# Cross-attention pair kernel: output halves earlier in the step, attention products in 64x64 tiles, softmax in PSUM, small work moved to ScalarE, y blocks behind x

## The chip, the cores and the metric
The kernel runs on one core of a Trainium2 chip. The metric is the device time of that core in microseconds (us), the median of the runs. The profile shows one execution: its span runs from the first instruction to the last.

## What is computed
32 batches; `x` and `ctx` are (32, 128, 1024) in float32, channels by positions, 8 heads of 16 channels. Cut to what matters:

```python
# first layer, both directions, rgb = x, geo = ctx, as (positions, channels)
attn = softmax((q.T @ k) * scale)          # 16 x 16 for each head, over channels
res  = (v @ attn) @ proj.T                 # once with q of x, k and v of ctx; once the other way
x1   = (rgb + res_p2r).T + (geo + res_r2p).T
# second layer: q, k from ctx, v from x1
scores = einsum('bhdl,bhel->bhde', q, k) / sqrt(E)
out    = einsum('bhde,bhel->bhdl', softmax(scores), v)
o      = Wo @ out + bo + x1
y      = (o - mean(o)) * rsqrt(var(o) + eps) * gn_w + gn_b   # mean, var over channels and positions
```

The attention is over channels, so all scores of a batch follow from two 128x128 products over the positions (x against ctx, ctx against ctx) and the sums of ctx. The whole of both layers is then one 128x256 matrix for each batch, applied to x and ctx, and a shift for each channel.

## The kernel before
The batches go in pairs, 16 of them. A step (h, u) has up to three parts, for three consecutive pairs: **front** loads and transposes pair p and makes its gram, **middle** turns the gram of pair p-1 into its matrix, **back** applies the matrix of pair p-2 and normalises. `steps` calls step (0,0) with front alone, (0,1) with front and middle, then 14 with all three in a loop, one with middle and back, one with back. Each engine runs its own `step`, an order written out by hand, and waits on counting semaphores. The batches of a pair are b = 0, 1; there are four slots for data (`raw`, `xy_hi`, `xy_lo`, `t`, `res`).

- **Front.** SyncE (SP) loads x and ctx to `raw`, and ctx once more in 32x32-ready blocks to `y_blocks` (`load_blocks`, four DMAs of 128 KB). TensorE transposes x in two groups of four (`x_transpose`, L297, into `tpx`), ScalarE copies them to `t` (L492), VectorE transposes the y blocks itself (L654). `gram_chunks` (L320) makes eight products of 128x257 for a batch in `gacc`; the last column is the sums. `gram_out` (ScalarE, L519) empties `gacc`. For the output products ScalarE splits x and y into a high part (`split_high`, L528), GpSimd makes the low part in four pieces (`split_low`, L911).
- **Middle.** `u_products` (L364, L367), copied by ScalarE (L497) and VectorE (`u3_out`, L755); `keys_times_sums` (VectorE, L735); `scores` (L377 to L392), 32x32 blocks of two heads by column tiles in `mid0`, six in each 32-row block. `shift_scores` adds a mask (L763), finds and subtracts the maximum; ScalarE takes the exponential (L501); `softmax_out` sums and inverts, and the weights go to the diagonal blocks of `attn`, one block of rows by VectorE (L785), three by GpSimd (L899). `z_products` (L402) multiplies each of the six 128x128 `attn` with a weight matrix; ScalarE copies (L505, L506); `m_products` (L408 to L413); VectorE adds the identity (L794, L802); `pq_products` (L422); ScalarE and VectorE split the result in `pq_hi` (L510) and `pq_lo` (L658).
- **Back.** `out_half` (L340 to L345): six products of 512 columns for half a batch, in one of two banks `oacc`; ScalarE copies it to `res` (L535), VectorE takes statistics (L665), `half_moments` and `partition_moments` (L689); TensorE spreads the moments over the channels (`group_moments`, L352, tile `stat`); `moments_out`, `neg_variance` and `variance` on VectorE; `deviation` on GpSimd (L918) gives `rstd`; `norm_scale` on VectorE (L721, L724); `normalise` on ScalarE (L549); then SP stores.

TensorE's instructions for a float32 product count double in the profile: four products are eight instructions. The products of `out_half` have fp32r operands and count once. The order of TensorE around the change:

```python
if middle: scores(p - 1)
if front and middle: gram_chunks(h, u, 0, 0, 4)
if back and (front or middle): out_half(h - 1, u, 1, 0)
if front and middle: x_transpose(h, u, 1, 0); gram_chunks(h, u, 0, 4, 6)
if middle: z_products(p - 1)
if back and (front or middle): out_half(h - 1, u, 1, 1)
```

## Time and profile before

| | us |
|---|---|
| three runs | 375.89 (median), 373.75, 376.85 |
| the profiled execution | 376.88 |
| its span | 375.1 |
| TensorE busy | 347.5 (93% of the span) |
| VectorE busy | 263.1 (70%) |
| GpSimd busy | 215.2 (57%) |
| ScalarE busy | 214.0 (57%) |
| granted TensorE clock, mean | 0.982 |
| moved by DMA | 67.29 MB, mean 179 GB/s |

A busy share is a mean over all stages, so it says which engine to look at first, not what a wait costs. A timeline row gives start, length, engine, line, operation, output and inputs with their shapes, the count of instructions, and in brackets the idle time before it with what ended it. TensorE's instructions overlap: the difference of two starts is what a group costs, its length is longer. Positions in the text are us from the start of the span.

### The profile page before, as it was taken

Reading aid. Unit: us, or ns where it says so; the run is one execution under the profiler, and the core shown is the slowest. Engines: PE = TensorE matmul, PEld = TensorE weight load, DVE = VectorE, ACT = ScalarE, POOL = GpSimd, SP = SyncE. Lnnn points to the kernel's source line nnn. Section 1 sums busy time; section 2 is a strip of 40 time slices with the busy share of each in tenths; the row PEclk is TensorE's granted clock in tenths of the full one; section 3 lists DMA queues with packets and bytes.
Section 4 is the critical chain, followed back from the end, with each engine's and each line's share of the span. In section 5 each row is a group of like instructions: output and inputs, shape, how many; then the busy total and the mean of one; then the engine's idle time right before and its main releaser. Section 6 shows DMA issues by size and latency. Waiting matters only on the chain.

```text
span 375.1 us, 7768 instructions
## 1 busy us (share of the span) xinstructions
PE 347.5 (93%) x2422; PEld 296.1 (79%) x2422; DVE 263.1 (70%) x653; ACT 214.0 (57%) x333; POOL 215.2 (57%) x323
## 2 busy tenths in 40 slices
PE   6887699999999999999999999999999999999772
PEld 3775588888888888888888888888888888888651
DVE  1365247777779686877779686877779686876474
ACT  2365236666566566666566566756666566766212
POOL 0099507676483837676583837576583837576001
PEclk9999879999999999999999999999999999999898
DMA  7653854664656566575746556565656564202022
GB/s 264 231 171 101 286 173 140 209 218 160 213 203 195 208 181 219 198 219 162 260 163 197 192 185 231 182 221 170 247 166 195 196 186 181 112 0 112 2 113 112
DMA packets 30250, 67.29 MB, mean 179 GB/s; under 512 B 2336, under 2 KB 17824, under 8 KB 30240
## 3 DMA queue, kind: packets, MB, share of 16 engines
q1 hardware_dynamic: 30240, 67.17, 53.9%
q8 instruction: 5, 0.08, 0.1%
q14 instruction: 5, 0.04, 0.0%
HBM read 50.39 MB, written 16.78 MB: 179 GB/s over the span
## 4 chain that ended last, share of the span: by engine, by line
PE 84%; DMA 4%; POOL 3%; DVE 3%; ACT 3%; issue 2%; SPq 0%; POOLq 0%
PE gacc L320 29%; PE oacc L340 8%; PE oacc L345 8%; PE oacc L341 8%; PE tpx L297 7%; PE mid L402 6%; PE mid L364 4%; PE mid L422 4%; POOL xy_lo L911 3%; DMA raw<-in_x 3%; PE mid L367 2%; PE mid L408 2%; PE mid L409 2%; PE mid L411 2%; DMA raw<-in_ctx 2%
## 5 line engine op out<-in xcount | busy, mean ns | idle before, releaser
L911 POOL TENSOR_TENSOR xy_lo<-raw,xy_hi 128x256 fp32r<-128x256 f32 x256 | 178.4, 739 | 20.5 <-ACT xy_hi L528 18.2
L320 PE MATMUL gacc<-t 128*128 128x257 f32 x512 | 129.6, 391 | 5.4 <-ACT gram L519 5.4
L320 PEld LDWEIGHTS gacc<-t 128*128 128x128 f32 x512 | 92.5, 193 | 18.5 <-issue 6.7
L899 POOL TENSOR_TENSOR attn<-probs,sinv 32x192 f32<-32x192 f32 x46 | 25.6, 557 | 91.3 <-DVE sinv L779 89.5
L528 ACT ACTIVATE xy_hi<-raw 128x1024 fp32r<-128x1024 f32 x64 | 67.3, 1054 | 0.0
L654 DVE STREAM_TRANSPOSE t<-y_blocks 128x512 f32<-128x512 f32 x60 | 67.1, 1119 | 0.0
L535 ACT ACTIVATE res<-oacc 128x512 f32<-128x512 f32 x60 | 35.8, 596 | 53.6 <-PE oacc L345 53.6
L665 DVE BATCH_NORM_STATS2 hstat<-res 128x6 f32<-128x512 f32 x60 | 40.7, 678 | 36.3 <-ACT res L535 36.3
L340 PE MATMUL oacc<-xy_hi,pq_hi 128*128 128x512 f32 x124 | 56.6, 457 | 0.7 <-ACT pq_hi L510 0.7
L341 PE MATMUL oacc<-xy_lo,pq_hi 128*128 128x512 f32 x124 | 49.6, 400 | 0.0
L492 ACT ACTIVATE t<-tpx 128x512 f32<-128x512 f32 x64 | 38.0, 593 | 18.0 <-PE tpx L297 18.0
L297 PEld LDWEIGHTS tpx<-cst,raw 128*128 128x128 f32 x256 | 38.7, 191 | 9.4 <-issue 3.7
L297 PE MATMUL tpx<-cst,raw 128*128 128x128 f32 x256 | 40.2, 281 | 3.3 <-DMA raw<-in_x 3.3
L345 PE MATMUL oacc<-xy_hi,pq_lo 128*128 128x512 f32 x124 | 39.8, 402 | 0.0
L549 ACT ACTIVATE res<-res,nbias,nscale 128x1024 f32<-128x1024 f32 x29 | 35.9, 1237 | 3.5 <-DVE nbias L724 3.5
L918 POOL TENSOR_TENSOR rstd<-var,cst 128x2 f32<-128x2 f32 (+1 forms) x17 | 11.6, 680 | 43.2 <-DVE var L712 43.2
L735 DVE TENSOR_SCALAR sk<-wt,gram 128x128 f32<-128x128 f32 x32 | 19.5, 648 | 17.6 <-ACT gram L519 17.6
L510 ACT ACTIVATE pq_hi<-mid 128x512 fp32r<-128x512 f32 x16 | 9.6, 597 | 35.9 <-PE mid L422 35.9
L402 PEld LDWEIGHTS mid<-wt,attn 128*128 128x128 f32 x192 | 23.7, 195 | 6.7 <-issue 3.6
L402 PE MATMUL mid<-wt,attn 128*128 128x128 f32 x192 | 25.3, 283 | 3.9 <-DVE attn L785 2.1
L345 PEld LDWEIGHTS oacc<-xy_hi,pq_lo 128*128 128x128 f32 x124 | 23.9, 193 | 5.6
L340 PEld LDWEIGHTS oacc<-xy_hi,pq_hi 128*128 128x128 f32 x124 | 24.1, 195 | 4.2 <-ACT pq_hi L510 0.9
(98 smaller groups left out, 434.0 us busy)
## 6 DMA issues: line engine op xcount, KB each, us to landing
raw<-in_x SPq DMA_DIRECT2D x32, 512.0 KB, 4.0
raw<-in_ctx SPq DMA_DIRECT2D x32, 512.0 KB, 7.9
out<-res SPq DMA_DIRECT2D x32, 512.0 KB, 8.2
y_blocks<-in_ctx SPq DMA_DIRECT2D x120, 128.0 KB
wt<-in_weights SPq DMA_DIRECT2D x1, 896.0 KB, 8.0
cst<-in_consts SPq DMA_DIRECT2D x1, 147.0 KB, 3.3
quad<-in_quad_rows SPq DMA_DIRECT2D x1, 32.0 KB, 7.0
vec<-in_vectors SPq DMA_DIRECT2D x1, 2.0 KB, 6.5
```

The source lines that it names most:

```text
L297: mm = pe.transpose(tpx[i][:, c, :], chunks[:, HC * i + c], ident)
L320: mm = pe.matmul(gacc[:, 0:2 * C + 1], t[slot][:, c, C:2 * C], t[slot][:, c, :], start=(c == 0), stop=(c == CH - 1))
L340: pe.matmul(bank[:, :], whi, xy_hi[slot][:, s, cols], start=(s == 0), stop=False)
L341: pe.matmul(bank[:, :], whi, xy_lo[slot][:, s, cols], start=False, stop=False)
L345: mm = pe.matmul(bank[:, :], pq_lo[u][:, b, s, :], xy_hi[slot][:, s, cols], start=False, stop=(s == 1))
L402: mm = pe.matmul(dst, attn[:, 2 * i + a, :], w(name), start=True, stop=True)
L492: act.activation(t[slot][:, HC * i:HC * (i + 1), 0:C], tpx[i][:, :, :], ACT.Copy)\
L528: act.activation(xy_hi[slot][:, s, :], raw[slot][:, s, :], ACT.Copy).then_inc(split_hi, 1)
L549: act.activation(res[2 * u + b][:, :], res[2 * u + b][:, :], ACT.Identity, bias=nbias[:, b:b + 1], scale=nscale[:, b:b + 1]).then_inc(norm ...
L654: dve.transpose(dst, blocks[:, HC * i:HC * (i + 1)]).then_inc(yt_ready, 1)
L665: dve.bn_stats(hstat[:, b, half, :], res[2 * u + b][:, half * HALF:(half + 1) * HALF])\
L911: piece = pool.tensor_tensor(xy_lo[slot][:, s, cols], raw[slot][:, s, cols], xy_hi[slot][:, s, cols].bitcast(f32), ALU.subtract)
```

## The change
- **TensorE order.** Both groups of transposes of the first batch stand at the step's start, then the u products, then the output halves in twos, two ahead of the scores and two behind. All of the first gram is behind them, with a wait for `attn` one chunk ahead of the z products. In the last middle step (no front) the order is u, half, scores, two halves, wait for `attn`, half, z.
- **z products.** `attn` keeps only 64 columns; each product is a 64x64 tile, row group g into the bank `mid[:, g]`, with `tile_position`. The second of each two goes crosswise, so its output lies in the other half of the partitions, and is multiplied by weights whose halves are exchanged (`w_rot`, two more DMAs at the start).
- **Softmax.** Masked scores, differences and exponentials stay in `mid0`; all four blocks of `attn` are made by VectorE, none by GpSimd.
- **ScalarE** takes over `keys_times_sums` and `norm_scale`, the first behind the last `normalise` of a step, the second ahead of the first.
- **SP.** The y blocks of a slot are loaded behind its x also for the first pair of the loop, where they stood ahead of everything.
- **Warm-up** products read a zeroed tile of their own. VectorE's and GpSimd's orders follow.

```diff
-        attn = sb("attn", [C, 6, C])
+        attn = sb("attn", [C, 6, H64])
+        warm = sb("warm", [C, 4 * C])
...
-        mid0 = pb("mid0", [C, HALF])
-        mid1 = pb("mid1", [C, HALF])
+        mid = pb("mid", [C, 2, HALF])
+        mid0, mid1 = mid[:, 0, :], mid[:, 1, :]
         stat = pb("stat", [C, HALF])
+        sc = mid0[:, 0:6 * W32].rearrange("p (i c) -> p i c", c=W32)
+        probs = mid0[:, 6 * W32:12 * W32].rearrange("p (i c) -> p i c", c=W32)
...
             sp.dma_start(wt[:, :, :], weights).then_inc(weights_in, 16)
+            k = WNAMES.index("prT")
+            sp.dma_start(w_rot[0:H64, :, :], weights[H64:C, k:k + 2, :]).then_inc(weights_in, 16)
+            sp.dma_start(w_rot[H64:C, :, :], weights[0:H64, k:k + 2, :]).then_inc(weights_in, 16)
             load_x(0, 2)
             load_blocks(0, 2)
             load_x(0, 3)
             load_blocks(0, 3)
             load_y(0, 2)
             load_y(0, 3)
-            load_blocks(1, 0)
-            load_blocks(1, 1)
 
...
                         load_x(h + 1, 2 * u + b)
                         if middle:
                             sp.wait_ge(yt_ready, 2 * n + 2)
-                            load_blocks(h + 1, 2 * u + b)
                         else:
                             sp.wait_ge(y_first_done, 2 * b + 2)
+                        load_blocks(h + 1, 2 * u + b)
                         load_y(h + 1, 2 * u + b)
...
+            def z_operands(p):
+
+                pe.wait_ge(attn_ready, p + 1)
+
             def z_products(p):
 
-                pe.wait_ge(attn_dve_ready, p + 1)
-                pe.wait_ge(attn_pool_ready, p + 1)
-                for i, name in enumerate(("vp", "vr", "oT")):
-                    for a in range(2):
-                        dst = mid1[:, (2 * i + a) * C:(2 * i + a + 1) * C] if i < 2 else mid0[:, a * C:(a + 1) * C]
-                        mm = pe.matmul(dst, attn[:, 2 * i + a, :], w(name), start=True, stop=True)
+                for s in range(3):
+                    for r in range(2):
+                        i, a, name = ((0, s, "vp"), (1, s, "vr"))[r] if s < 2 else (2, r, "oT")
+                        for g in range(2):
+                            k = g ^ r
+                            rows, cols = slice(H64 * g, H64 * (g + 1)), slice(H64 * k, H64 * (k + 1))
+                            mm = pe.matmul(mid[cols, g, s * C:(s + 1) * C], attn[rows, 2 * i + a, :], w(name)[rows, :],
+                                           start=True, stop=True, tile_position=(H64 * g, H64 * k))
                 mm.then_inc(z_done, 1)
 
             def m_products(p):
 
-                pe.wait_ge(z12_ready, p + 1)
-                pe.matmul(mid1[:, 0:2 * C], w("ppT"), z[:, 0, :, :], start=True, stop=True)
-                pe.matmul(mid1[:, 2 * C:4 * C], w("prT"), z[:, 1, :, :], start=True, stop=True).then_inc(m12_done, 1)
-                pe.wait_ge(z3_ready, p + 1)
-                pe.matmul(mid0[:, 0:2 * C], w("v"), z[:, 2, :, :], start=True, stop=True).then_inc(m3_done, 1)
+                pe.wait_ge(z_ready, p + 1)
+                pe.matmul(mid1[:, 0:2 * C], w("ppT"), z[:, 0, 0:2, :], start=True, stop=True)
+                pe.matmul(mid1[:, 2 * C:4 * C], w_rot[:, 0, :], z[:, 1, 0:2, :], start=True, stop=True).then_inc(m12_done, 1)
+                pe.matmul(mid0[:, 0:C], w("v"), z[:, 0, 2, :], start=True, stop=True)
+                pe.matmul(mid0[:, C:2 * C], w_rot[:, 1, :], z[:, 1, 2, :], start=True, stop=True).then_inc(m3_done, 1)
                 pe.wait_ge(abv_ready, p + 1)
                 pe.matmul(mid0[:, 2 * C:2 * C + 2], w("oT"), abv[:, :], start=True, stop=True)\
                     .then_inc(wo_abv_done, 1)
...
+            def keys_times_sums(p):
+
+                if isinstance(p, int) and p < 1:
+                    act.wait_ge(weights_in, 80)
+                else:
+                    act.wait_ge(scores_done, p)
+                act.wait_ge(gram_ready, 2 * p + 2)
+                for a in range(2):
+                    last = act.activation(sk[:, a, :], w("kT"), ACT.Copy, scale=gram[:, a, 2 * C:2 * C + 1])
+                last.then_inc(sk_ready, 1)
+
+            def norm_scale(p, bs=BOTH, last=False):
+
+                count = p + 1 + bs.start
+                act.wait_ge(rstd_ready, count)
+                if bs.start == 0:
+                    act.wait_ge(normed, 2 * p + (1 if last else 2))
+                    if last:
+                        act.wait_ge(last_normed, 1)
+                act.activation(nscale[:, bs], rstd[:, bs], ACT.Copy, scale=col("gn_w")).then_inc(nscale_ready, 1)
+                act.wait_ge(nscale_ready, count)
+                for b in range(bs.start, bs.stop):
+                    shift = act.activation(nbias[:, b:b + 1], cmu[:, b:b + 1], ACT.Identity, bias=col("gn_b"),
+                                           scale=nscale[:, b:b + 1])
+                shift.then_inc(norm_ready, 1)
...
-                act.activation(probs[:, :, :], sc_d[:, :, :], ACT.Exp).then_inc(exp_ready, 1)
+                act.activation(probs[:, :, :], sc[:, :, :], ACT.Exp).then_inc(exp_ready, 1)
...
                 act.wait_ge(z_done, p + 1)
-                act.activation(z[:, 0:2, :, :], mid1[:, :], ACT.Copy).then_inc(z12_ready, 1)
-                act.activation(z[:, 2, :, :], mid0[:, 0:2 * C], ACT.Copy).then_inc(z3_ready, 1)
+                act.activation(z[0:H64, :, :, :], mid[0:H64, :, 0:3 * C].rearrange("p r (s c) -> p r s c", c=C), ACT.Copy)
+                act.activation(z[H64:C, :, :, :], mid[H64:C, ::-1, 0:3 * C].rearrange("p r (s c) -> p r s c", c=C),
+                               ACT.Copy).then_inc(z_ready, 1)
...
+                dve.wait_ge(norm_ready, p + 1 + bs.start)
                 dve.tensor_tensor(cmu[:, bs], cshift[u][:, bs], gmom[:, 0, bs], ALU.subtract)
...
-            def norm_scale(p, bs=BOTH, last=False):
-                count = p + 1 + bs.start
...
-                dve.tensor_scalar(nscale[:, bs], rstd[:, bs], col("gn_w"), None, ALU.mult).then_inc(nscale_ready, 1)
...
-            def keys_times_sums(p):
-
...
-                    last = dve.tensor_scalar(sk[:, a, :], w("kT"), gram[:, a, 2 * C:2 * C + 1], None, ALU.mult)
-                last.then_inc(sk_ready, 1)
-
...
+                dve.tensor_tensor(sc[:, :, :], sc[:, :, :], mask6[:, :, :], ALU.add).then_inc(masked, 1)
                 dve.wait_ge(masked, p + 1)
-                dve.tensor_reduce(smax[:, :], sc_m[:, :, :], AX.X, ALU.max).then_inc(max_ready, 1)
+                dve.tensor_reduce(smax[:, :], sc[:, :, :], AX.X, ALU.max).then_inc(max_ready, 1)
...
+                dve.tensor_tensor(sc[:, :, :], sc[:, :, :], smax[:, :].unsqueeze(2).broadcast_to([C, 6, W32]),
+                                  ALU.subtract).then_inc(shifted, 1)
+
+            def softmax_out(p):
...
-                for j in range(quads):
+                if not (isinstance(p, int) and p < 1):
+                    dve.wait_ge(z_done, p)
+                for j in range(QUADS):
                     q = slice(W32 * j, W32 * (j + 1))
-                    last = dve.tensor_tensor(attn[q, :, q], probs[q, :, :],
+                    half = slice(W32 * (j % 2), W32 * (j % 2 + 1))
+                    last = dve.tensor_tensor(attn[q, :, half], probs[q, :, :],
                                              sinv[q, :].unsqueeze(2).broadcast_to([W32, 6, W32]), ALU.mult)
-                last.then_inc(attn_dve_ready, 1)
+                last.then_inc(attn_ready, 1)
...
-                if back and (front or middle):
+                if back and front:
                     half_stats(h - 1, u, 0, 1)
-                if front and middle:
+                if middle:
                     softmax_out(p - 1)
-                if middle and not front:
-                    softmax_out(p - 1, LAST_DVE_QUADS)
                 if front and middle:
                     y_transpose(h, u, 1, 0)
+                if back and middle and not front:
+                    half_stats(h - 1, u, 0, 1)
                 if back and (front or middle):
...
-                if front and middle:
-                    y_transpose(h, u, 1, 1)
-                if back and (front or middle):
                     half_stats(h - 1, u, 1, 1)
                     half_moments(p - 2)
                     partition_moments(p - 2, u)
-                if middle:
-                    n12_out(p - 1)
-                if back and (front or middle):
+                if front and middle:
+                    y_transpose(h, u, 1, 1)
+                if back and front:
                     moments_out(p - 2)
                     neg_variance(p - 2, u)
-                if middle:
+                    variance(p - 2)
+                if middle:
+                    n12_out(p - 1)
                     n3_out(p - 1)
-                if back and (front or middle):
+                    c_out(p - 1, 1 - u)
+                if back and middle and not front:
+                    moments_out(p - 2)
+                    neg_variance(p - 2, u)
                     variance(p - 2)
-                if middle:
-                    c_out(p - 1, 1 - u)
-                if back and (front or middle):
-                    norm_scale(p - 2)
                 if middle:
                     pq_low(p - 1, 1 - u)
...
-            def softmax_out(p, split, first=DVE_QUADS):
-
...
-                    last = pool.tensor_tensor(attn[q, :, q], probs[q, :, :],
...
-                if middle:
-                    if front:
-                        softmax_out(p - 1, 2 * (4 * h + 2 * u))
-                    else:
-                        softmax_out(p - 1, 2 * B, LAST_DVE_QUADS)
                 if front:
                     split_low(h, u, 0, 0)
                     split_low(h, u, 0, 1)
+                    split_low(h, u, 1, 0)
                 if back and (front or middle):
                     deviation(p - 2)
                 elif back:
                     for b in range(2):
                         deviation(p - 2, slice(b, b + 1))
                 if front:
-                    split_low(h, u, 1, 0)
                     split_low(h, u, 1, 1)
```

TensorE in the loop, from the transposes of the second batch (`tpx`) to the products with `z`, before; `mid<-wt,attn` are the z products, `oacc` an output half:

```order
L297 MATMUL tpx<-cst,raw 128x128 x4
L315 REGISTER_ALU
L320 MATMUL gacc<-t 128x257 x2
L402 MATMUL mid<-wt,attn 128x128 x6
L340 MATMUL oacc<-xy_hi,pq_hi 128x512
L341 MATMUL oacc<-xy_lo,pq_hi 128x512
L340 MATMUL oacc<-xy_hi,pq_hi 128x512
L341 MATMUL oacc<-xy_lo,pq_hi 128x512
L345 MATMUL oacc<-xy_hi,pq_lo 128x512 x2
L297 MATMUL tpx<-cst,raw 128x128 x4
L408 MATMUL mid<-z,wt 128x256
```

The same place now, with two chunks more of the gram (`gacc`) ahead of the z products:

```order
L297 MATMUL tpx<-cst,raw 128x128 x4
L315 REGISTER_ALU
L320 MATMUL gacc<-t 128x257 x4
L407 MATMUL mid<-wt,attn 64x128 x12
L315 REGISTER_ALU
```

The output half that stood between the z products and the products with `z` is gone from there; it stands ahead of the transposes.

TensorE in the loop, from the last product of m (`abv`) to the second batch's gram and pq (`nmat`), before; `stat` is the moments' product:

```order
L413 MATMUL mid<-abv,wt 128x2
L320 MATMUL gacc<-t 128x257 x2
L352 MATMUL stat<-mom,cst 128x4
L315 REGISTER_ALU
L320 MATMUL gacc<-t 128x257 x4
L422 MATMUL mid<-nmat 128x128 x4
```

Now, from the first batch's last four gram chunks to the second batch's first four:

```order
L320 MATMUL gacc<-t 128x257 x4
L297 MATMUL tpx<-cst,raw 128x128 x4
L352 MATMUL stat<-mom,cst 128x4
L414 MATMUL mid<-z,wt 128x256
L415 MATMUL mid<-z,w_rot 128x256
L416 MATMUL mid<-z,wt 128x128
L417 MATMUL mid<-z,w_rot 128x128
L419 MATMUL mid<-abv,wt 128x2
L315 REGISTER_ALU
L320 MATMUL gacc<-t 128x257 x4
```

Between the end of one gram in `gacc` and the start of the next there was only the moments' product; now also a group of transposes and the m products.

ScalarE in the loop, from the last split of a step (`xy_hi`) to its last normalise (`res<-res`), before:

```order
L528 ACTIVATE xy_hi<-raw 128x1024
L510 ACTIVATE pq_hi<-mid 128x512
L548 ISA
L549 ACTIVATE res<-res,nbias,nscale 128x1024
L514 REGISTER_ALU
L519 ACTIVATE gram<-gacc 128x257
L549 ACTIVATE res<-res,nbias,nscale 128x1024
```

The same place now, with the scale (`nscale`), the shift (`nbias`) and, behind the last normalise, the key products (`sk`) and the u copy:

```order
L521 ISA
L524 ACTIVATE nscale<-rstd,vec 128x2
L527 ACTIVATE nbias<-cmu,vec,nscale 128x1 x2
L585 ISA
L586 ACTIVATE res<-res,nbias,nscale 128x1024
L547 ACTIVATE pq_hi<-mid 128x512
L551 REGISTER_ALU
L556 ACTIVATE gram<-gacc 128x257
L586 ACTIVATE res<-res,nbias,nscale 128x1024
L513 ACTIVATE sk<-wt,gram 128x128 x2
L532 REGISTER_ALU
L533 ACTIVATE u<-mid 128x512
```

`pq_hi` and the second copy of `gram` now stand behind the scale and the first normalise, and u's copy behind the key products.

SP at the start, from the first block load to the first load of the loop, before:

```order
L215 DMA y_blocks<-in_ctx 128x1x256 x4
L209 DMA raw<-in_ctx 128x1024 x2
L215 DMA y_blocks<-in_ctx 128x1x256 x8
L206 DMA raw<-in_x 128x1024
L209 DMA raw<-in_ctx 128x1024
```

The same place now:

```order
L214 DMA y_blocks<-in_ctx 128x1x256 x4
L208 DMA raw<-in_ctx 128x1024 x2
L205 DMA raw<-in_x 128x1024
L214 DMA y_blocks<-in_ctx 128x1x256 x4
L208 DMA raw<-in_ctx 128x1024
L205 DMA raw<-in_x 128x1024
```

Eight block DMAs stood ahead of the loop's first `raw<-in_x`; now four stand behind it, and four behind the next one.

## Rows read from the trace of the kernel before

**Rows 1.** The page's first part: busy us, share of the span, instructions.

```profile
PE 347.5 (93%) x2422; PEld 296.1 (79%) x2422; DVE 263.1 (70%) x653; ACT 214.0 (57%) x333; POOL 215.2 (57%) x323
```

**Rows 2.** The chain that ended last, in order of time: start, us, what.

```profile
57.51 0.87 PE gacc L320 x4
58.38 1.34 PE mid L402 x12
...
330.74 0.87 PE gacc L320 x4
```

**Rows 3.** Timeline of TensorE, 136.5 to 158 us.

```profile
136.50 0.61 PE L297 MATMUL tpx<-cst,raw 128*128 128x128 f32 x4
137.03 0.32 PE L377 MATMUL mid<-u,wt 128*32 128x64 f32 x8
...
137.63 2.01 PE L320 MATMUL gacc<-t 128*128 128x257 f32 x8
...
146.92 1.11 PE L320 MATMUL gacc<-t 128*128 128x257 f32 x4
148.02 0.39 PE L352 MATMUL stat<-mom,cst 128*128 128x4 f32 x2
148.60 1.98 PE L320 MATMUL gacc<-t 128*128 128x257 f32 x8 [0.20 <-ACT gram L519]
...
153.05 0.60 PE L297 MATMUL tpx<-cst,raw 128*128 128x128 f32 x4
153.41 0.48 PE L340 MATMUL oacc<-xy_hi,pq_hi 128*128 128x512 f32 x1
...
154.89 1.02 PE L364 MATMUL mid<-wt,gram 128*128 128x256 f32 x4
```

**Rows 4.** Timeline of ScalarE, 136.5 to 158 us.

```profile
152.38 1.24 ACT L549 ACTIVATE res<-res,nbias,nscale 128x1024 f32<-128x1024 f32 x1 [0.28 <-DVE nbias L724]
```

**Rows 5.** Groups by line and shape, ScalarE's z copies.

```profile
L505 ACT ACTIVATE z<-mid 128x512 f32<-128x512 f32 x16 | 9.6, 600 | 15.5 <-PE mid L402 15.5
...
L506 ACT ACTIVATE z<-mid 128x256 f32<-128x256 f32 x16 | 6.1, 378 | 0.0
```

**Rows 6.** Timeline of VectorE, 136.5 to 158 us.

```profile
140.24 0.34 DVE L785 TENSOR_TENSOR attn<-probs,sinv 32x192 f32<-32x192 f32 x1
...
140.89 1.12 DVE L654 STREAM_TRANSPOSE t<-y_blocks 128x512 f32<-128x512 f32 x1
...
145.87 0.69 DVE L665 BATCH_NORM_STATS2 hstat<-res 128x6 f32<-128x512 f32 x1 [2.26 <-ACT res L535]
```

**Rows 7.** Timeline of VectorE and GpSimd, 0 to 60 us.

```profile
25.22 0.57 DVE L755 SCALAR_TENSOR_TENSOR u<-wt,gram,mid 128x128 f32<-128x128 f32 x2
...
29.39 0.64 DVE L785 TENSOR_TENSOR attn<-probs,sinv 32x192 f32<-32x192 f32 x1
...
18.61 11.22 POOL L911 TENSOR_TENSOR xy_lo<-raw,xy_hi 128x256 fp32r<-128x256 f32 x16 [18.16 <-ACT xy_hi L528]
```

**Rows 8.** SP's own issues, 0 to 60 us.

```profile
22.18 12.99 SPq L215 DMA_DIRECT2D y_blocks<-in_ctx  x8
35.30 1.19 SPq L206 DMA_DIRECT2D raw<-in_x  x1
```

**Rows 9.** Timeline of TensorE, 0 to 70 us: the loop's first two steps begin.

```profile
45.09 1.11 PE L297 MATMUL tpx<-cst,raw 128*128 128x128 f32 x4 [3.31 <-DMA raw<-in_x]
...
68.95 0.60 PE L297 MATMUL tpx<-cst,raw 128*128 128x128 f32 x4
```

**Rows 10.** Busy by stretch: engines (instructions), then clock, DMA share, GB/s.

```profile
44.00:48.00 4.00, 2.91 (x9) 2.53 (x10) 0.00 (x0) 0.60 (x1) 0.00 (x0) 0.54 0.47 187
```

**Rows 11.** Timeline of TensorE, 326 to 376 us.

```profile
342.00 0.58 PE L340 MATMUL oacc<-xy_hi,pq_hi 128*128 128x512 f32 x1
...
350.74 2.25 PE L402 MATMUL mid<-wt,attn 128*128 128x128 f32 x12 [2.11 <-DVE attn L785]
...
360.95 0.50 PE L340 MATMUL oacc<-xy_hi,pq_hi 128*128 128x512 f32 x1 [0.69 <-ACT pq_hi L510]
```

More of the change, by code:

```diff
@@ L553, in step @@
                 p = 2 * h + u
-                if front:
+                if front and not middle:
+                    for b in range(2):
+                        for i in range(2):
+                            xt_out(h, u, b, i)
+                    gram_out(p, 0)
+                    split_high(h, u, 0, 0, back)
+                    gram_out(p, 1)
+                    keys_times_sums(p)
+                    split_high(h, u, 0, 1, back)
+                    split_high(h, u, 1, 0, back)
+                if middle:
+                    u12_out(p - 1)
+                if front and middle:
                     xt_out(h, u, 0, 0)
```

155 lines of the change are left out of this document (61 added, 94 removed).

## The prediction

> **What bounds the kernel now.** I read the page's busy shares first: TensorE is busy 93% of the span, no other engine over 70% [rows 1]. Then the chain of waits: through the loop it never leaves TensorE, and the same piece returns at 57.51 and, 13 steps later, at 330.74 us, so a step lasts 273.23 / 13 = 21.02 us [rows 2]. Next, TensorE's timeline of one step: almost back to back, with one bubble. Four instructions of a gram (4 x 0.217 = 0.87 us) start at 146.92, so end at 147.79; the next gram starts at 148.60 [rows 3]. In those 0.81 us stand the moments' product, which cannot start before its statistics are ready, and the wait for ScalarE to empty `gacc`; the product alone is worth 0.2, so 0.6 us are lost a step. Outside the loop two stretches are bad. At the loop's entry TensorE waits 3.31 us for `raw<-in_x` [rows 9], whose DMA was issued only at 35.30, after eight y-block DMAs that held SP's queue 12.99 us [rows 8]; the granted clock then falls: 0.54 over 44 to 48 us, so nearly all of that at the lower level, 1.2 of 2.4 GHz [rows 10]. And in the last step with a middle part it waits 2.11 us for `attn` [rows 11].
>
> **The change part by part, in a steady step.**
> z products: six full products of 128 columns took 1.34 us, 12 instructions of 0.11 [rows 2]. Now there are 12 products of 64x64, so 24 instructions of 128 columns: one after another 24 x 0.11 = 2.67 us, four at a time 0.67. The nearest row is the scores: 40 instructions in 32-column tiles, 8x64 + 16x32 + 16x64 = 2048 columns, 1.78 us at 0.11 per 128 columns, took 0.60 us from 137.03 to 137.63 [rows 3], a factor 3.0. So 2.67 / 3.0 = 0.89; with four equal tiles and long columns I take 0.85 including the switches: 0.48 saved, bounds +1.3 (serial) to -0.67.
> The Trainium skill, "TensorEngine Tiling (Array Packing)", Tiling Modes, says that changing the tiling mode drains the array. The row agrees: four transposes ahead of the scores take 0.53 us to the next start (136.50 to 137.03), elsewhere 0.36 (153.05 to 153.41) [rows 3]. By that rule, paid at entry and exit on top of ideal overlap, z costs 0.67 + 0.34 = 1.0, and 16 steps come out 2.4 us later than my sum.
> Products with `z`: 4 x 256-column and 4 x 128-column instructions instead of 6 x 256, as many columns: nothing.
> The bubble: `gacc` is now followed by a transpose, the moments' product and the products with `z` (0.45 + 0.2 + 1.45 us) before the next gram (columns at 0.217 per 257), more than the 0.81 that emptying needs. 0.6 saved, minus about 0.03 for the new place of the u products: they need the second gram out 0.81 us after its end, with only two groups of transposes ahead (0.36 by 153.05 to 153.41 [rows 3]; I take 0.4 each).
> Sum for a step: 0.48 + 0.6 - 0.03 = 1.05, so 21.02 becomes 19.97.
>
> **What must stay hidden.** From the step's first transpose, TensorE now has transposes to 0.8, u to 2.0, two output halves (1.48 each, 153.41 to 154.89 [rows 3]) to 5.0, scores to 5.7, two halves to 8.7, transpose and three gram chunks to 10.4, where it waits for `attn`; one chunk and z to 11.7; gram and transpose to 13.9; moments; m to 15.5; gram to 17.3; pq to 18.2; gram to 20.0.
> VectorE: the first `attn` operation starts 2.61 after the scores end (137.63 [rows 3] to 140.24 [rows 6]): 8.3. Four at about 0.29 a start (two PSUM readers in 0.57 [rows 7]) end at 9.5, 0.9 before the wait. Before, one `attn` operation and abv took 0.65 to the next start (140.24 to 140.89); abv so adds 0.36, then a y transpose (1.12) and a statistic (0.69, less what overlaps) reach 11.5 to 11.6. From the last statistic to the moments' product it took 2.15 (145.87 [rows 6] to 148.02 [rows 3]): 13.7 against TensorE's 13.9. Slack 0.2, the thinnest.
> With sources in PSUM the `attn` operations should not meet GpSimd: one with both sources in SBUF took 0.64 at 29.39 and two reading PSUM 0.57 at 25.22, both while GpSimd split (18.61 to 29.83) [rows 7]. The Trainium skill, "SBUF — State Buffer", Who interferes with whom, says a VectorE operation with two SBUF inputs and a GpSimd read block each other; here the trace agrees. If the rule held for the new form too, the third rival below is what follows.
> ScalarE: its copies cost 600 ns for 512 columns and 378 for 256 [rows 5], so 0.87 ns a column and 0.155 fixed. Each half-partition z copy of 768 columns is 0.82, two 1.55, against 0.98 before: from z's end (11.9) to 13.45, m starts at 14.1: hidden, slack 0.6. A normalise takes 1.24 [rows 4] where 0.155 + 0.89 = 1.04 would do without its two pointer operands, so 0.1 each: scale and shift cost 0.26 + 2 x 0.36 = 1.0 on ScalarE, the key products 2 x 0.37. Before, normalise began 4.36 us after the moments' product (148.02 to 152.38 [rows 3, 4]) with the scale on the slowed VectorE. Even so it would start at 18.45, end at 19.7, pq_high (0.60) at 20.3, where the last gram can be emptied from 20.25. By my price it is 1 us earlier. Hidden; without that cover each us is one on u.
> GpSimd loses three operations, but `rstd` now stands behind three splits instead of two: twelve pieces at 0.70 (16 in 11.22 [rows 7]) from 6.8, when ScalarE has made the first, to 15.2; the variance is ready about 15.3, so nothing waits.
>
> **Outside the loop.** Entry: in 45.09 to 68.95 a step took 23.86, 2.84 too long, behind a 3.31 wait [rows 9]: 6.15 us. Now x goes ahead of the y blocks. Its issue waits for the first pair's splits; ScalarE empties the second gram before the second split, so that comes at about 27 instead of 24 us, still 8 before 35.30. The 12.99 us of blocks then run beside step one. I count 6.1 back.
> First middle step: the second gram of the first pair starts some 0.8 earlier, as `gram_out` no longer stands behind a split. `attn` no longer queues behind GpSimd's splits. Against it two splits and the key products stand ahead of u's copy (1.5 us idle), and about 2.5 remain before `attn`. A wait of 2.11 at the end came with a first z group of 2.25 instead of 1.34 [rows 11], so the clock may drop. I take 1.6 saved, bounds -1 to 3.
> Last middle step: from 342.00 to the last outputs at 360.95 are 18.95 us [rows 11]. New order: u only 0.8 after the gram, then 1.2 + 1.5 + 0.7 + 3.0 to 7.2, `attn` at 7.9, half and z to 10.25, the z copies in the open to 12.1, m to 13.5, sums, pq and pq_high to 16.2. That is 2.7 less; the open 1.85 us may cost clock: I take 2.2, bounds 0 to 3.5. The very end gains about 0.2, as the first batch's scale no longer waits behind VectorE's statistics.
>
> **Sum.** 14 x 1.05 = 14.7, + 6.1 + 1.6 + 2.2 + 0.2 = 24.8. The profiled execution took 376.88 (span 375.1 and 1.8 around it), so 352.1; it lies 1.0 above the runs' median 375.89. I say 352.
>
> **The rivals.**
> Only two tiles overlap: z is 1.33 + 0.2 = 1.53, 16 x 0.68 = 10.9 more: 363. For it: 64-row tiles do not occur before; against: the scores' factor of 3.
> The slower side: the tiles run one after another, z 2.67 + 0.2. 16 x 2.02 = 32.3: 384. It decides from z = 0.85 + 24.8 / 16 = 2.4 us.
> VectorE's chain is the bound: four `attn` operations at 0.64 add 1.4, less the slack 1.2 a step, 17 us: 369; a slip half as large over the slack (0.6) gives 360. For it: the slack of 0.2; against: rows 7. Between them I name 361, nearer to the small slip.
> The entry stall stays (the DMA queue is the limit, whatever the order): 358. Against it: the blocks alone moved at 128 KB in 1.6 us, and the x load needs only its own turn.
>
> **How the numbers follow.** Forecast 0.55, two tiles 0.15, VectorE chain 0.15, entry 0.10, serial 0.04, something unseen 0.01. Range 346 (z at 0.67, 3 us; both ends at their best, 3 us) to 364; what lies above is part of the two-tile case, of VectorE's and the serial one. About 1% can be told from no change: faster 0.93, same 0.03, slower 0.04.
>
> **What would show it.** Right: z groups of 24 instructions with the next start 0.8 to 0.9 us on; loop period 20.0; no idle ahead of the gram behind the moments; x issued near 27 us and no wait at the loop's entry, clock at full there. Wrong: z of 1.3 or more; idle before `stat` or before z with VectorE as releaser; u waiting for `gram` behind pq_high; clock near 0.5 in the first or last middle step.

## The result, and the profile after

The changed kernel took 365.02 us (median of 10 runs, 363.63 to 366.64), the kernel before 375.57 on the same chips (10 runs, 372.36 to 377.72): ratio 0.972, interval 0.969 to 0.976. It is 10 us faster, where 24 were forecast, and 365.02 lies outside the range of 346 to 364. The profiled execution took 365.62 us with a span of 363.8, so 11.3 of span went. A ratio is taken over the runs that lie within 1.5% of the fastest of their kernel, so it need not be the quotient of two medians.

The page's busy line; VectorE and GpSimd have less to do than in [rows 1], ScalarE more, and TensorE is at 93% still:

```profile
PE 338.3 (93%) x2646; PEld 281.7 (77%) x2646; DVE 246.4 (68%) x620; ACT 250.2 (69%) x414; POOL 188.9 (52%) x277
```

The chain of waits (start, us, what), which through the loop was TensorE's alone in [rows 2], and its shares on the page (TensorE had 84% before, VectorE 3%; `issue` is time in which the engine waited for nothing that the profile shows):

```profile
102.62 1.74 PE gacc L320 x8
...
130.60 0.16 PE mid L392 x8
...
138.09 1.34 DVE mom L740 x2
...
139.47 0.39 PE stat L352 x2
...
331.00 1.76 PE gacc L320 x8
```

```profile
PE 56%; DVE 31%; issue 7%; ACT 3%; DMA 2%; SPq 0%; DVEq 0%; POOLq 0%; POOL 0%; ACTq 0%
```

A step now lasts (331.00 - 102.62) / 11 = 20.76 us, 0.26 less than 21.02 and 0.79 more than the 19.97 of the prediction. And the chain leaves TensorE once a step, and for long: from the end of the scores (130.76) to `stat` (139.47) it runs on VectorE and its small gaps, 8.7 us in which the softmax, `attn`, `abv`, a transpose and the statistics follow each other, with `mom`, the moments, last. TensorE's timeline shows what that costs, with the z products and the place where the bubble was in [rows 3]:

```profile
156.61 0.89 PE L407 MATMUL mid<-wt,attn 64*64 64x128 f32 x24
157.42 2.01 PE L320 MATMUL gacc<-t 128*128 128x257 f32 x8
159.27 0.61 PE L297 MATMUL tpx<-cst,raw 128*128 128x128 f32 x4
160.24 0.39 PE L352 MATMUL stat<-mom,cst 128*128 128x4 f32 x2 [0.36 <-DVE mom L740]
160.49 0.68 PE L414 MATMUL mid<-z,wt 128*128 128x256 f32 x2
```

Read the starts. The z products cost 0.81 (156.61 to 157.42) and no longer 1.34. Four transposes cost 0.44 at that place, so the product `stat` could have started at 159.71; it starts at 160.24, 0.53 late. The bubble at `gacc` is gone, and another of nearly its size stands in front of `stat`. VectorE's timeline in the same step, and GpSimd's row beside it:

```profile
153.83 1.44 DVE L814 TENSOR_TENSOR attn<-mid,sinv 32x192 f32<-32x192 f32 x4
155.31 0.75 DVE L818 TENSOR_TENSOR abv<-abv_s,sinv 128x2 f32<-128x2 f32 x1
155.98 1.12 DVE L705 STREAM_TRANSPOSE t<-y_blocks 128x512 f32<-128x512 f32 x1
157.04 1.23 DVE L716 BATCH_NORM_STATS2 hstat<-res 128x6 f32<-128x512 f32 x2
...
158.85 1.34 DVE L740 SCALAR_TENSOR_TENSOR mom<-mom,pstat 128x1 f32<-128x1 f32 x2
...
152.52 8.35 POOL L919 TENSOR_TENSOR xy_lo<-raw,xy_hi 128x256 fp32r<-128x256 f32 x12 [7.77 <-ACT xy_hi L565]
```

The same three operations in the last step with a middle part, where GpSimd has nothing to split:

```profile
339.63 1.45 DVE L814 TENSOR_TENSOR attn<-mid,sinv 32x192 f32<-32x192 f32 x4
341.11 0.16 DVE L818 TENSOR_TENSOR abv<-abv_s,sinv 128x2 f32<-128x2 f32 x1
...
344.71 0.35 DVE L740 SCALAR_TENSOR_TENSOR mom<-mom,pstat 128x1 f32<-128x1 f32 x2
```

`attn`, whose larger source is in PSUM, is as long in both. `abv` and `mom` have both sources in SBUF: a product of two columns takes 0.16 us by itself and 0.75 beside the splits, two of one column 0.35 and 1.34. That is 1.6 us a step on VectorE's chain, and the 1.34 stands just ahead of `stat`.

Outside the loop: the x load is issued at 27.00 (35.30 in [rows 8]) and TensorE's row at the entry has no wait, where [rows 9] have one of 3.31; the granted clock is 1.00 there, not 0.54 as in [rows 10]. In the first middle step there are two waits, and behind them a stretch with a granted clock of 0.71, so part of it at the lower level, 1.2 of 2.4 GHz. SP's row, then TensorE's, then the windows (busy us of the engines, clock, DMA share, GB/s):

```profile
27.00 0.33 SPq L205 DMA_DIRECT2D raw<-in_x  x1
```

```profile
25.51 0.32 PE L377 MATMUL mid<-u,wt 128*32 128x64 f32 x8 [1.44 <-ACT u L533]
...
30.74 1.12 PE L320 MATMUL gacc<-t 128*128 128x257 f32 x2 [2.61 <-DVE attn L814]
...
41.96 1.05 PE L297 MATMUL tpx<-cst,raw 128*128 128x128 f32 x8
```

```profile
32.00:36.00 4.00, 4.00 (x36) 3.32 (x33) 1.08 (x2) 2.55 (x4) 4.00 (x7) 0.71 0.72 219
...
44.00:48.00 4.00, 4.00 (x56) 3.04 (x56) 2.51 (x5) 2.95 (x6) 0.00 (x0) 1.00 0.76 211
```

Where the 11.3 us of span are: 14 steps by 0.26 are 3.6; the entry 6.0; the last middle step, up to the last outputs, 2.0. The start with the first middle step takes back 0.2, and so does the end behind the last outputs.

### The profile page after: what moved, and what is told of

It reads as the page before. It is cut to its first block, busy times and chain, and to the rows that moved or that the text cites. A ratio compares the mean times of both kernels' runs of the same rounds, so it can differ in the third digit from the quotient of the medians.

```text
span 363.8 us, 8203 instructions
## 1 busy us (share of the span) xinstructions
PE 338.3 (93%) x2646; PEld 281.7 (77%) x2646; DVE 246.4 (68%) x620; ACT 250.2 (69%) x414; POOL 188.9 (52%) x277
## 4 chain that ended last, share of the span: by engine, by line
PE 56%; DVE 31%; issue 7%; ACT 3%; DMA 2%; SPq 0%; DVEq 0%; POOLq 0%; POOL 0%; ACTq 0%
PE gacc L320 18%; DVE hstat L716 7%; DVE mom L740 5%; PE oacc L340 4%; PE oacc L345 4%; PE oacc L341 4%; PE tpx L297 4%; PE mid L428 4%; DVE t L705 4%; PE mid L364 4%; DVE attn L814 3%; DVE abv L818 3%; PE mid L414 2%; PE mid L415 2%; PE mid L367 2%
## 5 line engine op out<-in xcount | busy, mean ns | idle before, releaser
L320 PE MATMUL gacc<-t 128*128 128x257 f32 x512 | 127.2, 391 | 3.2 <-DVE attn L814 2.6
L320 PEld LDWEIGHTS gacc<-t 128*128 128x128 f32 x512 | 94.0, 194 | 17.9 <-DVE attn L814 3.0
L340 PE MATMUL oacc<-xy_hi,pq_hi 128*128 128x512 f32 x124 | 51.9, 418 | 2.2 <-DVE attn L814 1.4
L297 PEld LDWEIGHTS tpx<-cst,raw 128*128 128x128 f32 x256 | 36.4, 192 | 4.5 <-DMA cst<-in_consts 1.4
L709 DVE TENSOR_TENSOR pq_lo<-mid,pq_hi 128x512 fp32r<-128x512 f32 x16 | 11.1, 692 | 40.6 <-ACT pq_hi L547 40.6
L297 PE MATMUL tpx<-cst,raw 128*128 128x128 f32 x256 | 37.4, 279 | 0.3 <-DMA cst<-in_consts 0.3
L556 ACT ACTIVATE gram<-gacc 128x257 f32<-128x257 f32 x32 | 12.4, 386 | 23.2 <-PE gacc L320 23.2
L341 PEld LDWEIGHTS oacc<-xy_lo,pq_hi 128*128 128x128 f32 x124 | 23.4, 189 | 4.0
L783 DVE SCALAR_TENSOR_TENSOR u<-wt,gram,mid 128x128 f32<-128x128 f32 x32 | 9.7, 345 | 24.7 <-PE mid L367 24.7
L814 DVE TENSOR_TENSOR attn<-mid,sinv 32x192 f32<-32x192 f32 x64 | 22.5, 351 | 0.7
```

The lines of the kernel that those rows point to most:

```text
L297: mm = pe.transpose(tpx[i][:, c, :], chunks[:, HC * i + c], ident)
L320: mm = pe.matmul(gacc[:, 0:2 * C + 1], t[slot][:, c, C:2 * C], t[slot][:, c, :], start=(c == 0), stop=(c == CH - 1))
L340: pe.matmul(bank[:, :], whi, xy_hi[slot][:, s, cols], start=(s == 0), stop=False)
L341: pe.matmul(bank[:, :], whi, xy_lo[slot][:, s, cols], start=False, stop=False)
```

## The experiments

All ratios are against the kernel before, of the same chip; differences that are worked out from them are taken at 375.6 us. The steps are taken from the starts of one group over eight to ten steps.

**1. The moments out of SBUF.** `pstat`, the moments of a partition, and `abv_s` go to free columns of the PSUM bank `stat`. Each slowed operation then has one source in SBUF.

```diff
-        abv_s = sb("abv_s", [C, 2])
-        pstat = sb("pstat", [C, 2, 2])
+        pstat = stat[:, 16:20].rearrange("p (b m) -> p b m", m=2)
+        abv_s = stat[:, 32:34]
```

> The changed kernel with two small tiles of VectorE (pstat, the moments of each batch, and abv_s, the sums for abv) in PSUM instead of SBUF, so that L740 and L818 read one source of SBUF and one of PSUM. Theory (VectorE's chain ends late because its operations with two SBUF sources wait for GpSimd's splits): the two mom operations fall from 1.34 us to about 0.45, abv from 0.75 to about 0.25, the wait of TensorE ahead of stat (0.53 us a step) goes, the loop period falls from 20.76 to about 20.25, and the time from 365.0 to about 358. Rival A (these small operations are slow by themselves, PSUM or not): durations and time as they are, 365. Rival B (something else ends at the same moment and takes the wait over): mom shorter, but a new idle of TensorE elsewhere, 363 to 365.

359.87 us (356.79 to 361.9), ratio 0.955 [0.949, 0.961]: by the ratios 6.5 us below the changed kernel, by the medians 5.2. VectorE's rows, beside the same GpSimd splits, and TensorE's:

```profile
151.55 0.16 DVE L818 TENSOR_TENSOR abv<-stat,sinv 128x2 f32<-128x2 f32 x1
...
154.46 0.34 DVE L740 SCALAR_TENSOR_TENSOR mom<-mom,stat 128x1 f32<-128x1 f32 x2
```

```profile
152.91 0.89 PE L407 MATMUL mid<-wt,attn 64*64 64x128 f32 x24
153.72 2.01 PE L320 MATMUL gacc<-t 128*128 128x257 f32 x8
155.57 0.61 PE L297 MATMUL tpx<-cst,raw 128*128 128x128 f32 x4
156.01 0.28 PE L352 MATMUL stat<-mom,cst 128*128 128x4 f32 x2
```

The operations cost what they cost by themselves, `stat` follows 0.44 behind the transposes, and a step is (315.35 - 153.79) / 8 = 20.20 us. So 0.56 of the 0.79 a step is this one cause. 14 steps by 0.56 would be 7.8 us; part of that went into a wait for the first store, as told in experiment 10.

**2. The tiles undone** in the changed kernel: six 128x128 products, `attn` in full blocks, z in the old layout.

```diff
-                for s in range(3):
...
-                                           start=True, stop=True, tile_position=(H64 * g, H64 * k))
+                for i, name in enumerate(("vp", "vr", "oT")):
+                    for a in range(2):
...
+                        mm = pe.matmul(dst, attn[:, 2 * i + a, :], w(name), start=True, stop=True)
```

> The changed kernel with the z products as before: six full products of 128 columns, full attn blocks, z copied in 0.98 us, three m products. All orders stay as changed. Theory (in the loop TensorE waits 0.53 us for VectorE's moments, whose chain does not pass through z): z takes 1.33 instead of 0.81, the wait ahead of stat shrinks from 0.53 to about 0, period 20.8, time 365 to 367, so the 64x64 tiles brought next to nothing. Rival (the time saved in z counts): period 21.3, 16 x 0.52 = 8 us more, 373.

366.11 us, ratio 0.971 [0.965, 0.978], against the changed kernel's 0.972. So the tiles bring next to nothing here. TensorE's rows say why:

```profile
156.45 1.91 PE L320 MATMUL gacc<-t 128*128 128x257 f32 x8
158.19 1.50 PE L404 MATMUL mid<-wt,attn 128*128 128x128 f32 x12
159.53 1.91 PE L320 MATMUL gacc<-t 128*128 128x257 f32 x8
161.27 0.61 PE L297 MATMUL tpx<-cst,raw 128*128 128x128 f32 x4
161.91 0.38 PE L352 MATMUL stat<-mom,cst 128*128 128x4 f32 x2
```

z is 1.34, but `stat` is only 0.2 late instead of 0.53, and a step is 20.74 against 20.76: VectorE sets when `stat` starts. And the grams ahead of and behind full products cost 1.74 each (156.45 to 158.19, 159.53 to 161.27), those beside the 64x64 tiles 1.84 and 1.85 (154.77 to 156.61, 157.42 to 159.27). So a switch of tiling costs 0.1 at either edge here.

**3. Both: moments in PSUM, full z products.** How much are the tiles worth where VectorE is not late?

```diff
-                for s in range(3):
...
+                for i, name in enumerate(("vp", "vr", "oT")):
...
-        pstat = sb("pstat", [C, 2, 2])
+        pstat = stat[:, 16:20].rearrange("p (b m) -> p b m", m=2)
```

> Moments and abv sums in PSUM, as in the first experiment, and the z products full, as in the second. Theory (the 64x64 tiles are worth their 0.52 us a step as soon as VectorE's chain no longer ends last): period 20.20 + 0.5 = 20.7, 7 to 8 us over the first experiment's 359.9, 367. Rival (z is hidden by something else too): within 2 us of the first experiment, 360 to 362.

361.95 us, ratio 0.965 [0.956, 0.973]; a step is (324.17 - 139.68) / 9 = 20.50. Against 20.20 the tiles save 0.30 a step: the 0.53 of z less the two edges. By the steps that is an estimate of 5 us over the kernel, but only once `mom` is no longer late. The times show less: 2.1 us by the medians and 3.6 by the ratios, whose intervals overlap, and 361.95 lies where the rival put it. So the 0.30 a step is shown by the trace and the gain in the total is not.

**4. SP's order alone, in the kernel before.**

```diff
-            load_blocks(1, 0)
-            load_blocks(1, 1)
...
-                            load_blocks(h + 1, 2 * u + b)
                         else:
                             sp.wait_ge(y_first_done, 2 * b + 2)
+                        load_blocks(h + 1, 2 * u + b)
```

> The kernel before with one part of the change alone: at the loop's entry the x load goes ahead of the y blocks of its slot. Theory (order in SP's queue made the 3.31 us wait and the half clock behind it): no wait for raw<-in_x near 42 us, clock 1.0 there, loop period 21.02 as before, time about 6 us less than before, 369.5. Rival (the DMA engines are the limit at the entry, the rest of the change moved it): wait of 2 us or more remains, 373 to 376.

370.79 us, ratio 0.984 [0.978, 0.990]: 5.9 us. No wait for `raw` at the entry and a granted clock of 1.00 from 40 to 56 us; a step is 21.0 as before.

**5. The opposite: the changed kernel with SP's old order.**

```diff
+            load_blocks(1, 0)
+            load_blocks(1, 1)
...
+                            load_blocks(h + 1, 2 * u + b)
                         else:
                             sp.wait_ge(y_first_done, 2 * b + 2)
-                        load_blocks(h + 1, 2 * u + b)
```

> The changed kernel with SP's order at the loop's entry as before: the eight block DMAs of the loop's first pair ahead of its x. Theory (this order alone makes the wait at the entry, in either kernel): x issued near 36 us, a wait for raw<-in_x of 3 us or more, the granted clock near its lower level behind it, 5 to 6 us more than the changed kernel, 371. Rival (the other changes at the start had moved the entry as well): wait under 1 us, 365 to 367.

371.45 us, ratio 0.993 [0.989, 0.997]: 7.8 us are lost by the ratios, 6.4 by the medians. TensorE's row and the window behind it:

```profile
45.76 1.97 PE L299 MATMUL tpx<-cst,raw 128*128 128x128 f32 x8 [5.86 <-DMA raw<-in_x]
```

```profile
44.00:48.00 4.00, 2.24 (x10) 2.15 (x11) 0.00 (x0) 0.00 (x0) 0.00 (x0) 0.66 0.65 253
```

In the trace it is the wait of 5.86 and 1.5 in the two groups behind it, 7.3. The wait itself varies: 3.31 in [rows 9], 5.50 in the trace of experiment 7, which has the same order. So more than half of what the change brings (5.9 by experiment 4, 6.4 to 7.8 by this one, of 10.4 us) is this edit.

**6. The exponentials back in SBUF** (`probs` in SBUF, the rest as changed): the sources of `attn` are then both in SBUF.

```diff
-        probs = mid0[:, 6 * W32:12 * W32].rearrange("p (i c) -> p i c", c=W32)
+        probs = sb("probs", [C, 6, W32])
```

> The changed kernel with the exponentials (probs) written to SBUF instead of PSUM, so that the four attn operations and abv_m have two SBUF sources. Theory (two SBUF sources meet GpSimd's splits, one does not): attn starts 0.6 to 0.75 us apart instead of 0.37, abv_m longer, the wait ahead of stat grows by 1.1 to 1.6 us a step, 15 to 25 us more, 380 to 390. Rival (PSUM access is what makes the attn operations 0.37 instead of the 0.29 that I had taken): they fall to 0.29, wait ahead of stat 0.3 shorter, 361.

383.91 us, ratio 1.021 [1.014, 1.027]: slower than before the change. A step is 22.03. The four `attn` operations went from 1.44 to 3.07, and TensorE waits for them:

```profile
161.07 3.07 DVE L814 TENSOR_TENSOR attn<-probs,sinv 32x192 f32<-32x192 f32 x4
```

```profile
142.16 0.70 PE L320 MATMUL gacc<-t 128*128 128x257 f32 x2 [1.04 <-DVE attn L814]
```

In the last middle step of the same run, with both sources in SBUF and no splits beside it, `attn` takes what it takes from PSUM:

```profile
357.96 1.43 DVE L814 TENSOR_TENSOR attn<-probs,sinv 32x192 f32<-32x192 f32 x4
```

So PSUM costs nothing here and gains nothing by itself; it is the splits that make the difference. The softmax in PSUM is what lets VectorE take all of `attn` without a loss.

**7. The moments (and `abv_s`) in PSUM, in the kernel before.** Were they late there too?

```diff
-        pstat = sb("pstat", [C, 2, 2])
+        pstat = stat[:, 16:20].rearrange("p (b m) -> p b m", m=2)
```

> The kernel before with pstat and abv_s in PSUM and nothing else. Theory (there the gap ahead of the second gram ends with the emptying of gacc by ScalarE, so earlier moments change nothing): period 21.0, stat starts earlier, the next gram starts 0.8 us after the end of the one before as it did; 374 to 377. Rival (the moments were the cause of that gap): period 20.6 or less, 369 to 371.

376.31 us, ratio 1.000 [0.996, 1.004]. `stat` comes earlier, the next gram does not:

```profile
146.06 1.12 PE L320 MATMUL gacc<-t 128*128 128x257 f32 x4
147.01 0.28 PE L352 MATMUL stat<-mom,cst 128*128 128x4 f32 x2
147.74 1.98 PE L320 MATMUL gacc<-t 128*128 128x257 f32 x8 [0.45 <-ACT gram L519]
```

1.68 us from gram to gram, as in [rows 3] (146.92 to 148.60). The bubble there was the emptying of `gacc`, as the prediction had it.

**8. The moments' product behind m** instead of a place in PSUM:

```diff
-                if back and front:
-                    group_moments(p - 2)
                 if middle:
                     m_products(p - 1)
-                if back and middle and not front:
+                if back and (front or middle):
                     group_moments(p - 2)
```

> The changed kernel with one place in TensorE's order altered: the moments' product stands behind the m products, not ahead of them. Theory (the 0.53 us is slack of place: VectorE's chain is only 0.5 us late, and the m products cover it): no idle ahead of stat, but scale, normalise and pq_high about 1 us later and pq 0.2 to 0.3 later, since VectorE takes the moments before it adds the identity; period 20.3 to 20.6, 359 to 363. Rival (the chain behind the moments is then the bound): wait of pq for nmat or of u for gram of 0.5 or more, 365 or more.

361.28 us, ratio 0.960 [0.952, 0.968]; a step is 20.37, and `stat` has no idle time ahead of it. `mom` still takes 1.33, but a place 1.5 us later hides it, all but 0.17 us a step.

**9. ScalarE's order in the first middle step**, on top of the moments in PSUM: the copies of u and `t` stand ahead of the splits, the exponential behind one of them, and z's copy ahead of the last three.

```diff
+                if front and middle and not back:
+                    u12_out(p - 1)
+                    xt_out(h, u, 0, 0)
+                    xt_out(h, u, 0, 1)
+                    split_high(h, 0, 0, 1, False)
+                    exponent(p - 1)
+                    split_high(h, 0, 1, 0, False)
...
+                    z_out(p - 1)
```

> The first experiment's kernel, and in the first middle step alone ScalarE copies u and takes the exponential before the splits of the first pair, and copies z before the last splits. Theory (there TensorE waits 1.4 us for u and 2.6 us for attn because ScalarE has two splits, then two more, ahead of each; the granted clock falls behind the second wait): the waits become about 0.6 and 1.5 to 2, no or less half clock, 1.5 to 3 us less than the first experiment, 357.5. Rival (VectorE or GpSimd hold the step, or x comes later because its issue waits for these splits): no gain or a wait for raw<-in_x at the loop's entry, 360 or more.

359.09 us (357.58 to 362.53), ratio 0.959 [0.952, 0.965]. TensorE's waits there shrink, from 1.44 and 2.60 in experiment 1 (with 1.24 more for z's copy) to

```profile
23.48 0.32 PE L377 MATMUL mid<-u,wt 128*32 128x64 f32 x8 [0.79 <-DVE u L801]
...
27.96 0.77 PE L320 MATMUL gacc<-t 128*128 128x257 f32 x2 [1.87 <-DVE attn L832]
```

and the step from 20.2 to 18.9 us, yet the total cannot be told from experiment 1. The clock granted in the 4 us behind the second wait was 0.57 here, though that wait was shorter than the one of experiment 1, behind which it stayed at 1.00:

```profile
28.23 0.70 PE L320 MATMUL gacc<-t 128*128 128x257 f32 x2 [2.60 <-DVE attn L814]
```

**10. The same, with three useless products of 384 columns while TensorE waits for `attn`.**

```diff
                     gram_chunks(h, u, 0, 0, 3)
+                    if not back:
+                        for k in range(3):
+                            pe.matmul(oacc[0][:, 0:3 * C], t[0][:, k, 0:C], wt[:, 2 * k:2 * k + 3, :], start=True, stop=True)
```

> The kernel of the experiment on the first middle step (moments in PSUM, ScalarE's copies early), and three products of no use of 384 columns (about 1.9 us of TensorE, into a bank of oacc that is free) where TensorE waits for attn in that step. Nothing of the result depends on them. Theory (the wait of 1.87 us is followed by a stretch with a granted clock of 0.57, which costs about 1.4 us): wait gone, z 0.8 and the gram behind it 1.85 instead of 1.49 and 2.68, time 357.5. Rival (the clock falls for another reason, or in this step one time and not the next): the same slow z group, time 359 or more.

359.35 us (358.51 to 361.62), ratio 0.958 [0.952, 0.963]. In the step itself it did what was expected: no wait, clock 1.00, 17.3 us instead of 18.9. The total did not move, and the chain shows where the time went. ScalarE's row, and the chain's piece ahead of it:

```profile
87.04 0.60 ACT L575 ACTIVATE res<-oacc 128x512 f32<-128x512 f32 x1 [5.53 <-DMA out<-res]
```

```profile
79.22 7.79 DMA out<-res
```

ScalarE waited to write `res` until the first store had landed; the store was issued at 79.22, since SP's queue was busy with loads until then, and TensorE stood still behind it (clock 0.77, then 0.50 in 84 to 92 us). The same wait is in experiments 1, 2, 3, 8, 9 and 11 (3.1 to 4.6 us on ScalarE, 1.3 to 2.8 on TensorE), not in the changed kernel, where ScalarE comes to this write only at 87.33. In experiments 1, 3, 9, 10 and 11 the write starts at 86.5 to 87.6 as well, so what these kernels saved before that point is not in their times.

**11. SP's idle time used**: on experiment 9, one group of block loads ahead of SP's first wait.

```diff
             load_y(0, 2)
             load_y(0, 3)
+            load_blocks(1, 0)
...
                             sp.wait_ge(y_first_done, 2 * b + 2)
-                        load_blocks(h + 1, 2 * u + b)
+                        if middle or b == 1:
+                            load_blocks(h + 1, 2 * u + b)
```

> The kernel of e7 with four of the y-block DMAs of batch 4 moved ahead of the first wait of SP, where SP stood idle from 23.2 to 27.7 us. Theory (SP's queue, late from its first transfers on, is what makes the first stores late, and TensorE then waits for ScalarE, which waits for a store, near 83 to 87 us): each block group holds the queue about 5 us, so the first stores are issued 3 to 5 us earlier (79.61 in e7, so 75 to 76.5), the wait of ScalarE for out<-res is gone or under 3 us, and the time falls by 2 to 4 us to 355 to 357, with the later steps at 20.2 us as before. Rival (the queue is limited by its loads in every step, so the work moved ahead is lost again in some other wait, or the stores are late for the products' sake): stores at 79 or later, the wait at 81 to 87 as it was, and the time 358.5 to 360, as e7.

359.54 us (358.98 to 361.53), ratio 0.961 [0.956, 0.967]: the rival's. SP's issues:

```profile
21.57 6.80 SPq L214 DMA_DIRECT2D y_blocks<-in_ctx  x4
28.50 1.97 SPq L205 DMA_DIRECT2D raw<-in_x  x1
...
75.66 3.39 SPq L208 DMA_DIRECT2D raw<-in_ctx  x1
79.32 0.92 SPq L261 DMA_DIRECT2D out<-res  x2
```

The store is issued at 79.32, in experiment 9 it was 79.61. The blocks moved ahead came at the cost of the x load, which took 10.4 us to land and held TensorE 0.37 us at the entry. What exactly holds the first stores back (eight to nine us of issues for each batch in SP's one queue, or the order of loads and stores in it) stays open; an order with the stores ahead of the loads was not tried. Experiments 1, 9, 10 and 11 cannot be told apart by their times.

## Why the prediction was wrong, and where it was right

The mechanism was named, as the rival "VectorE's chain is the bound", with 360 to 369 us; that is where 365.02 lies. The step that failed is the sum in "What must stay hidden" that brings VectorE to `stat` at 13.7 against TensorE's 13.9, "slack 0.2", and lets the loop's 14.7 us stand on it: VectorE came at 14.5, and the loop brought 3.6.

- **The slack of VectorE's chain: the step that failed.** Counted from the step's first transpose (145.71 in the trace after), `attn` began at 8.12 (forecast 8.3), so the start was right. Four `attn` operations took 1.48 to the next start, not 1.16: the price was taken from another operation that reads PSUM. `abv` then took 0.67, not 0.36, and from the last statistic to `stat` it was 2.6, not 2.15. These are 0.3, 0.3 and 0.45 us too little. In sum `stat` came at 14.53 instead of 13.7, and TensorE was ready at 14.0. The prediction put `attn` through the question "two SBUF sources beside GpSimd?" and not `abv` and `mom`, which the change moved under the splits. 0.36 and 2.15 came from a place where GpSimd split for part of the time only, as these rows of VectorE and GpSimd in the kernel before show: at `abv` (it ended by 140.95) GpSimd ran its own `attn` blocks and no splits yet, and the splits ended at 147.82, within the two `mom` operations.

```profile
147.18 0.78 DVE L689 SCALAR_TENSOR_TENSOR mom<-mom,pstat 128x1 f32<-128x1 f32 x2
...
142.24 5.58 POOL L911 TENSOR_TENSOR xy_lo<-raw,xy_hi 128x256 fp32r<-128x256 f32 x8 [0.16 <-POOL attn L899]
```

  The rival gave the slip to `attn` slowed by GpSimd, which did not happen; experiment 1 shows that without the slow `mom` and `abv` the wait is gone with `attn` as long as before. That the time fell into the rival's 360 to 369 is thus in part luck: the chain was named, the operations were not. The Trainium skill says under "SBUF — State Buffer", Who interferes with whom, that a VectorE operation with two SBUF inputs and a GpSimd read block each other. The traces agree, down to operations of one column (0.35 against 1.34 for two), where the blocking is nearly all of the time.
- **z in 64x64 tiles.** The products: 0.81 for 0.85 forecast. The switch was taken as included; it fell on the neighbours, 0.1 on the gram at each side. By the Trainium skill, "TensorEngine Tiling (Array Packing)", Tiling Modes, that changing the mode drains the array, the prediction had 1.0 for z. 0.81 + 0.2 is the same sum, though not with the same parts: it took 0.34 for the two switches.
- **The bubble at `gacc`.** Right: it was the emptying (experiment 7), and it is gone. What was late next was VectorE.
- **A step with no wait.** 20.20 in experiment 1 against 19.97: 0.2 is the switch, the rest under 0.1.
- **The entry.** Right: 6.1 forecast; 5.9 by experiment 4, 6.4 to 7.8 by experiment 5, and no wait or lower clock in the trace.
- **The first middle step.** Wrong: 1.6 saved was taken, with the bounds at -1 and 3; from its start to its end it is 0.9 us longer than before (20.2 against 19.3), and with its start 0.7 earlier the whole is near nothing. The idle 1.5 ahead of the scores and 2.5 ahead of `attn` were forecast and came (1.44, 2.61); what they cost was taken too low. The lower clock behind them (0.71) does not explain it by itself: in experiment 1 the clock stayed at 1.00 behind the same waits and the step was 20.2 as well, with a wait of 1.24 for z's copy instead.
- **The last middle step.** Right: 2.0 for 2.2. `attn` and z's copy are waited for in the open (1.39 and 1.74 us), as forecast. The 0.2 of the very end did not come; the end is 0.2 longer.

So of 24.8 us the loop kept 3.6 of 14.7, the first middle step did not bring its 1.6 nor the end its 0.2; the entry and the last middle step came.

## What to carry to other kernels

Where a change moves work, list what the moved operations will run beside on the engine that shares their memory, the smallest ones too: one-column operations with two SBUF sources became four times as long beside GpSimd's reads, and two lines that put one source in PSUM were worth more than the 64x64 tiles. Before saving TensorE time in a step, ask whose result it waits for a few instructions later: the 64x64 tiles were worth nothing with VectorE late and 0.30 us a step without. And a slack of 0.2 us between two chains is no cover where each has terms priced from other operations; forecast it at the late side.

## What the runs showed that was not expected

- What an operation with two SBUF sources loses beside GpSimd's splits hardly hangs on its size: 0.16 becomes 0.75 us for two columns, 1.44 becomes 3.07 for four operations of 192 columns on 32 partitions. The excess is 0.4 to 0.6 for each operation in both cases.
- The same wait of TensorE was followed by a lower granted clock in one trace and not in another (2.61 us and 0.71 in the changed kernel, 2.60 and 1.00 in experiment 1; 1.87 and 0.57 in experiment 9); what decides it is open. Filling it with useless products came with 1.00, yet the total was the same: the time saved early went into the wait for the first store.
- SP's single queue is nearly full in the first steps (a batch's loads hold it some 9 us), and in experiment 11 the block loads moved ahead in it delayed the x load and brought the first store only 0.3 us forward. Two independent changes, the moments and the first middle step, thus ran into the same wait near 87 us.
